# Pieces of the score maxima spread over all slots of a unit, and the maxima turned and stored in two halves

## The diff under test

The pieces of a unit are dealt over 20 slots. 32 of its 38 are done in slots 3 to 19 of the unit before, and the last 6 in slots 0 to 2 of the unit itself. The maxima of queries 0 to 511 are turned and stored in slot 12 of the unit before, those of queries 512 to 1023 in slot 3 of the unit itself. The scores wait for the first half at slot 0 and for the second at slot 6 (`SECOND_HALF_AT`), where chunk 2 of the queries begins. `qp`, `mx` and `nm` have the half as an outer dimension. In the projections, the last 38 pieces run ahead of attention as before, with two turns at their end, and the first loads of q and k for attention are spread over chunks 10 to 13, one between two stores, instead of issued in two bursts ahead of the stores of chunks 10 and 11.

```diff
-PIECES_AT = dict(enumerate((3, 3, 3, 3, 2, 2, 1, 2, 2, 3, 2, 2, 3, 2, 2, 3)))
-MAX_AT = 17
+NEXT_AT = dict(enumerate((1, 2, 2, 2, 1, 3, 1, 3, 2, 3, 1, 3, 2, 2, 1, 2, 1), 3))
+OWN_AT = {0: 2, 1: 2, 2: 2}
+MAX_EARLY_AT, MAX_LATE_AT = 12, 3
+SECOND_HALF_AT = LAST_OF_C[CH // QC - 1] + 1
+AHEAD = [("piece", m) for m in range(len(PIECES))] + [("max", 0), ("max", 1)]
...
-        self.qp = [sb(f"qp{b}", [KM, HPG, SEQ], F16) for b in range(2)]
+        self.qp = [sb(f"qp{b}", [KM, CPB, HPG, CH], F16) for b in range(2)]
-        self.mx = sb("mx", [P, HPG, QT])
+        self.mx = sb("mx", [P, CPB, HPG, TPC])
-        self.nm = sb("nm", [HPG * QT, 2, P], F16)
+        self.nm = sb("nm", [HPG * TPC, CPB, 2, P], F16)
...
-def store_max(sp, units, b):
+def store_max(sp, units, b, half):
     for part in range(2):
-        sp.dma_start(units.qp[b][KQ + part:KQ + part + 1, :, :], units.nm[:, part, :]).then_inc(units.nm_stored, 16)
+        sp.dma_start(units.qp[b][KQ + part:KQ + part + 1, half, :, :], units.nm[:, half, part, :]
+                     ).then_inc(units.nm_stored[half], 16)
...
+def turn_maxima(pe, units, out, half):
+    return pe.transpose(out[0:HPG * TPC, 0:P], units.mx[:, half].rearrange("p h i -> p (h i)"), units.ident[:, :])
...
+def negative_maxima(dve, units, src, v, half):
+
+    dve.tensor_scalar(units.nm[:, half, 0, :], src[0:HPG * TPC, 0:P], -1 / MS, None, ALU.mult
+                      ).then_inc(units.nm_hi[half], 1)
+    dve.wait_ge(units.nm_hi[half], v + 1)
+    dve.scalar_tensor_tensor(units.nm[:, half, 1, :], src[0:HPG * TPC, 0:P], -1 / MS, units.nm[:, half, 0, :],
+                             ALU.mult, ALU.subtract).then_inc(units.released, 1)
...
-                def first_units(part):
-
+                def first_units(n, m):
+
+                    part = 2 * (n - LOAD_CHUNK) + (m == 6)
+                    if part < 0 or m not in (2, 6):
+                        return
...
+                    if part < 2 * 2 * CPB:
+                        load_qk(sp, units, qk_parts, 0, part // (2 * CPB), part // 2 % CPB, part % 2 == 0)
...
+            if self.this and (u > 0 or self.before):
+                n = sum(NEXT_AT.values()) + sum(OWN_AT.get(kk, 0) for kk in range(k))
+                out += [(u, k, "piece", u, m) for m in range(n, n + OWN_AT.get(k, 0))]
             if self.this and (u < UNITS - 1 or self.after):
-                n = sum(PIECES_AT.get(kk, 0) for kk in range(k))
-                out += [(u, k, "piece", u + 1, m) for m in range(n, n + PIECES_AT.get(k, 0))]
-                if k == MAX_AT:
+                n = sum(NEXT_AT.get(kk, 0) for kk in range(k))
+                out += [(u, k, "piece", u + 1, m) for m in range(n, n + NEXT_AT.get(k, 0))]
+                if k == MAX_EARLY_AT:
                     out.append((u, k, "max", u + 1, 0))
+            if self.this and (u > 0 or self.before) and k == MAX_LATE_AT:
+                out.append((u, k, "max", u, 1))
...
-                        pe.wait_ge(max_ready, UNITS * i + unit + 1)
-                        last = turn_maxima(pe, units, pw[:, bank])
+                        if m == 0:
+                            early = next(n for n, it in enumerate(stage.work)
+                                         if it[2:] == ("piece", unit, FIRST_OF_SECOND - 1))
+                            pe.wait_ge(released, before + early + 1)
+                        else:
+                            pe.wait_ge(max_ready, UNITS * i + unit + 1)
+                        last = turn_maxima(pe, units, pw[:, bank], m)
...
-                        if k == 0:
-                            pe.wait_ge(nm_stored, 32 * v + 32)
+                        if k in (0, SECOND_HALF_AT):
+                            pe.wait_ge(nm_stored[int(k > 0)], 32 * v + 32)
```

More of the change, by code:

```diff
@@ L148 @@
 TAIL = WO_AT_LAST[-1] + WO_STORE + 1 - NS
-assert sum(PIECES_AT.values()) == len(PIECES)
+assert sum(NEXT_AT.values()) + sum(OWN_AT.values()) == len(PIECES)
 FIRST_OF_SECOND = next(m for m, (i, _half, _heads, _n) in enumerate(PIECES) if i >= TPC)
-AHEAD = [("piece", m) for m in range(len(PIECES))] + [("max", 0)]
+assert sum(n for k, n in NEXT_AT.items() if k < MAX_EARLY_AT) >= FIRST_OF_SECOND
+SECOND_HALF_AT = LAST_OF_C[CH // QC - 1] + 1
+AHEAD = [("piece", m) for m in range(len(PIECES))] + [("max", 0), ("max", 1)]
 KQ = 3 * HD
@@ L244, in __init__ @@
         self.work_done, self.released, self.max_ready = sem("work_done"), sem("released"), sem("max_ready")
-        self.nm_hi, self.nm_stored = sem("nm_hi"), sem("nm_stored")
+        self.nm_hi = [sem(f"nm_hi{half}") for half in range(CPB)]
+        self.nm_stored = [sem(f"nm_stored{half}") for half in range(CPB)]
 def load_qk(sp, units, qk_parts, i, u, c, q):
@@ L252, in load_qk @@
     for term, part in enumerate((0, 1, 0) if q else (0, 0, 1)):
-        sp.dma_start((units.qp if q else units.kp)[b][term * HD:(term + 1) * HD, :, c * CH:(c + 1) * CH],
+        rows = slice(term * HD, (term + 1) * HD)
+        sp.dma_start(units.qp[b][rows, c] if q else units.kp[b][rows, :, c * CH:(c + 1) * CH],
                      qk_parts[i, m, part].rearrange("(h r) t -> r h t", r=HD)[:, :, c * CH:(c + 1) * CH]
@@ L277, in score_piece @@
     for s, h in enumerate(heads):
-        last = pe.matmul(out[:, s * n:(s + 1) * n], units.qp[b][0:KQ, h, i * P:(i + 1) * P],
+        last = pe.matmul(out[:, s * n:(s + 1) * n], units.qp[b][0:KQ, i // TPC, h, i % TPC * P:(i % TPC + 1) * P],
                          units.kp[b][0:KQ, h, half_ * CH:half_ * CH + n], start=(s == 0), stop=not diagonal,
@@ L285, in score_piece @@
     return last
-def turn_maxima(pe, units, out):
-    return pe.transpose(out[0:HPG * QT, 0:P], units.mx[:, :, :].rearrange("p h i -> p (h i)"), units.ident[:, :])
+def turn_maxima(pe, units, out, half):
+    return pe.transpose(out[0:HPG * TPC, 0:P], units.mx[:, half].rearrange("p h i -> p (h i)"), units.ident[:, :])
 def piece_maximum(dve, units, src, m, number):
@@ L295, in piece_maximum @@
     hh = slice(heads[0], heads[-1] + 1)
-    out = units.mx[:, hh, qt] if qt < TPC else units.mx2[:, hh, qt - TPC, half_]
+    out = units.mx[:, 0, hh, qt] if qt < TPC else units.mx2[:, hh, qt - TPC, half_]
     dve.tensor_reduce(out, src[:, 0:n * len(heads)].rearrange("p (h n) -> p h n", n=n), AX_X, ALU.max
@@ L300, in piece_maximum @@
         dve.wait_ge(units.released, number)
[L301 to L309, removed]
+        dve.tensor_reduce(units.mx[:, 1], units.mx2[:, :, :, :], AX_X, ALU.max).then_inc(units.max_ready, 1)
+def negative_maxima(dve, units, src, v, half):
[4 more added lines that the diff above has]
+                             ALU.mult, ALU.subtract).then_inc(units.released, 1)
 def qkv_phase(nc, x, w_qvk, w_o, w1, w2, vectors, weights, units, qk_parts, v_parts):
@@ L316, in qkv_phase @@
     STAGE = 4
-    FIRST_PIECES = (3, 3, 3, 3, 3, 3, 3, 3, 4, 4, 4, 3)
+    FIRST_PIECES = (3, 3, 3, 3, 3, 3, 3, 3, 4, 4, 4, 4)
     LOAD_CHUNK = 10
@@ L475, in store_peeled @@
                         pieces(n, m)
+                        first_units(n, m)
                         if n == SCALE_CHUNK and m == 3:
@@ L493, in first_units @@
                             sp.wait_ge(s, 16 * (QK // STAGE) * CPB + START)
[L494 to L498, removed]
+                    if part < 2 * 2 * CPB:
+                        load_qk(sp, units, qk_parts, 0, part // (2 * CPB), part // 2 % CPB, part % 2 == 0)
+                    elif part == 2 * 2 * CPB:
                         sp.wait_ge(v_stored, 16 * CPB + START)
@@ L525, in _ @@
                             load(2 * i + e + 2, e)
-                        if 2 * i + e >= LOAD_CHUNK:
-                            first_units(2 * i + e - LOAD_CHUNK)
                         store_peeled(i, e)
-                sp.wait_ge(units.released, len(AHEAD))
-                store_max(sp, units, 0)
+                for half in range(CPB):
+                    sp.wait_ge(units.released, len(PIECES) + half + 1)
+                    store_max(sp, units, 0, half)
                 for n in range(2):
@@ L535, in _ @@
                 sp.wait_ge(v_stored, 16 * NCH + START)
-                sp.wait_ge(units.nm_stored, 32)
+                for half in range(CPB):
+                    sp.wait_ge(units.nm_stored[half], 32)
             @block.gpsimd
@@ L641, in first_maxima @@
                         else:
-                            negative_maxima(dve, units, pt[:, at % 2], 0)
+                            negative_maxima(dve, units, pt[:, at % 2], 0, piece)
                 bias, th, wr, wi = (weights.vec[:, n, :] for n in range(4))
@@ L880, in first_item @@
                     else:
-                        pe.wait_ge(units.max_ready, 1)
-                        last = turn_maxima(pe, units, pt[:, at % 2])
+                        if piece == 0:
+                            pe.wait_ge(units.released, FIRST_OF_SECOND)
+                        else:
+                            pe.wait_ge(units.max_ready, 1)
```

(11 more changed lines are left out.)

## The computation

```python
def attn(h, Wqvk, Wo):                 # h = layernorm(x), 8 x 1024 x 512; 16 heads of 32
    q, v, k = split((h @ Wqvk).reshape(b, s, 3, 16, 32))
    scores = einsum('bshi,bthi->bsth', q, k) + causal_mask
    weights = softmax(scores / sqrt(512), axis=2)
    return einsum('bsth,bthi->bshi', weights, v).reshape(b, s, 512) @ Wo
x = x + layernorm(attn(layernorm(x), Wqvk, Wo))
x = x + layernorm(ffn(layernorm(x), W1, b1, ..., W2, b2))      # 512 -> 2048 -> 512, with sin and relu
```

## Where the time went without the edit

| | before |
|---|---|
| median of 3 executions | 3409.79 us (3408.65 to 3410.0) |
| the profiled execution's own time | 3411.96 us |
| its span | 3410.2 us |
| mean granted TensorE clock, share of full | 0.977 |
| TensorE matmul busy | 3194.2 us (94%) |
| VectorE busy | 2246.6 us (66%) |
| ScalarE busy | 2066.2 us (61%) |
| GpSimd busy | 1324.5 us (39%) |
| the reductions of the pieces, L297 | 1178 in the page's group, 730.0 us busy, 657 ns each |
| attention, by the engines' activity | about 602 to 2003 us |

### One profiled run, no edit

How to read it: one execution, slowest core, us unless ns; L and a number is a source line. 1 busy time by engine, 2 the same in 40 slices (tenths; PEclk the granted TensorE clock), 3 DMA queues, 4 the chain that set the end, 5 groups by cost and what they waited for, 6 DMA issues and landing times. The chain is left out here.

```text
span 3410.2 us, 76837 instructions
## 1 busy us (share of the span) xinstructions
PE 3194.2 (94%) x29988; PEld 1862.5 (55%) x29988; DVE 2246.6 (66%) x4217; ACT 2066.2 (61%) x2451; POOL 1324.5 (39%) x703
## 2 busy tenths in 40 slices
PE   6999998899899898989899979999999999999998
PEld 3444443666667676767666754444444444444443
DVE  5655455777777676767677745666666666666665
ACT  2323332988979797979798855555555555555554
POOL 1000000898979797989798960000000000000000
PEclk8999999999999999999999989999999999999999
DMA  4564852122222222222222231000000000000000
GB/s 139 183 216 146 246 188 95 46 65 80 66 84 63 85 59 88 66 79 67 76 77 73 66 110 57 25 25 25 25 25 25 25 25 25 25 25 25 25 25 25
DMA packets 193086, 246.67 MB, mean 72 GB/s; under 512 B 15936, under 2 KB 134912, under 8 KB 190592
## 3 DMA queue, kind: packets, MB, share of 16 engines
q1 hardware_dynamic: 192768, 242.24, 22.6%
HBM read 148.87 MB, written 92.80 MB: 71 GB/s over the span
## 5 line engine op out<-in xcount | busy, mean ns | idle before, releaser
L1338 POOL TENSOR_TENSOR a_prob_lo<-a_prob,a_prob_hi 128x2048 f16<-128x2048 f32 (+2 forms) x448 | 1191.8, 2690 | 175.8 <-ACT a_prob_hi L1244 174.3
L297 DVE TENSOR_REDUCE u_mx<-a_pw 128x4 f32<-128x512 f32 (+1 forms) x1178 | 730.0, 657 | 157.6 <-PE a_pw L283 118.8
L1234 ACT ACTIVATE a_prob<-a_pst,a_lift,w_exp_scale 128x1024 f32<-128x1024 f32 (+1 forms) x640 | 709.2, 1123 | 198.5 <-PE a_pst L1171 101.9
L1244 ACT ACTIVATE a_prob_hi<-a_prob 128x2048 f16<-128x2048 f32 (+2 forms) x448 | 583.4, 1302 | 0.0
L1655 ACT ACTIVATE f_hidden_work<-f_ph,w_turn,w_fold 128x512 f32<-128x512 f32 x256 | 199.1, 778 | 586.2 <-PE f_ph L1701 585.7
L1701 PE MATMUL f_ph<-f_xT,f_w 128*128 128x512 f16 x2304 | 528.7, 380 | 0.0
L1722 PE MATMUL f_py<-f_w,f_act 128*128 128x512 f16 x2280 | 523.3, 380 | 0.2
L1198 PE MATMUL a_acc<-u_vt,a_prob_hi 128*128 128x33 f16 x9216 | 466.5, 179 | 47.0 <-POOL a_prob_lo L1338 26.8
L1198 PEld LDWEIGHTS a_acc<-u_vt,a_prob_hi 128*128 128x128 f16 x9216 | 432.9, 97 | 127.8 <-DVE a_o L1275 27.9
L1171 PE MATMUL a_pst<-u_qp,u_kp 98*128 98x256 f16 (+1 forms) x2560 | 463.9, 267 | 37.4 <-issue 21.6
L215 POOL TENSOR_TENSOR s_ve<-s_mv,s_eps 128x4 f32<-128x4 f32 x31 | 8.8, 285 | 1245.6 <-DVE s_mv L201 1245.6
(11 more groups left out here) (182 smaller groups left out, 4031.8 us busy)
## 6 DMA issues: line engine op xcount, KB each, us to landing
qk_parts<-q_stage SPq DMA_DIRECT2D x128, 256.0 KB, 3.5
u_qp<-qk_parts SPq DMA_DIRECT2D x192, 128.0 KB, 2.7
u_kp<-qk_parts SPq DMA_DIRECT2D x192, 128.0 KB, 2.8
v_parts<-q_vstage SPq DMA_DIRECT2D x16, 1056.0 KB, 5.3
u_vt<-v_parts SPq DMA_DIRECT2D x32, 528.0 KB, 4.3
q_x<-in_L_attn_h_dram SPq DMA_DIRECT2D x16, 1024.0 KB, 10.2
q_raw<-in_L_ffn_W_dram SPq DMA_DIRECT2D x16, 1024.0 KB, 8.2
u_xr<-in_L_attn_h_dram SPq DMA_DIRECT2D x64, 256.0 KB, 3.0
```

The costliest lines, as they stand in the source:

```text
L297: dve.tensor_reduce(out, src[:, 0:n * len(heads)].rearrange("p (h n) -> p h n", n=n), AX_X, ALU.max).then_inc(units.released, 1)
L1234: act.activation(prob[:, k % PR, :, off:QC], pst[:, k % 2, :, off:QC], ACT.Exp, scale=exp_scale, bias=lift[:, :]).then_inc(exp_done, 1)
L1244: act.activation(prob_hi[:, first % HR:first % HR + steps, :, off:QC], prob[:, first % PR:first % PR + steps, :, off:QC], ACT.Copy).then_i ...
L1338: pool.tensor_tensor(prob_lo[:, first % HR:first % HR + steps, :, off:QC], prob[:, first % PR:first % PR + steps, :, off:QC], prob_hi[:, f ...
```

## On the chip

New time over old: 0.9842, so faster.

| | before | after |
|---|---|---|
| median | 3409.22 us (4 runs) | 3354.86 us (3354.61 to 3356.95, 4 runs) |
| ratio, 95% interval | | 0.9842 [0.9825, 0.9859] |
| span of the profiled execution | 3410.2 us | 3352.8 us |
| mean granted TensorE clock | 0.977 | 0.984 |
| TensorE matmul busy | 3194.2 us (94%) | 3167.8 us (94%) |

The two traces put it in two places. Attention starts 12.9 us earlier, and from its first exponential to its last it is 45.6 us shorter; what follows is 1.1 us longer.

What follows compares the result with a forecast made beforehand. The prediction took TensorE, though not alone, as closest to the limit in attention. From 3410 us, 25 us of waits won back and 6 us of added work summed to -19 us, so 3391 us, range 3368 to 3412.

Steps and rivals of the forecast that it cites:

- The direction: Whole kernel: faster by over 0.2% at chance 0.68, within 0.2% at 0.17, slower at 0.15.
- What bounds attention: Attention, 600 to 1960 us: TensorE closest to the limit, not alone; work moves from dense slots 0-3 to thin 16-19.
- I expect about half of the 50.4 us back, 25 us: Attention: of TensorE's 50.4 us of waits for maxima before pieces and transposes, about half vanish, 25 us won.
- +6 us for one more transpose and two more operations: Each of 32 units: one more transpose, two more 0.28 us VectorE operations, about 0.2 us of path a unit, 6 us.
- The danger of the late half: Slots 3 to 6: late maxima miss slot 6, TensorE stops about 1 us a unit, only 15 us won, about 3427 us.
- The prediction's 3.6 us: Late half's chain from slot 3 to landing, about 3.6 us; three slots are 5 to 6 us, fitting by some 1.5.

## Afterwards

### Why the prediction was wrong

It forecast 3391 us, 19 us won, in a range of 3368 to 3412; measured were 3354.86 us and 54.4 us won. The direction held, and the mechanism in attention in part; of the sum one term was priced too low by its method and one was missing. Of the 36 us by which the result lies under the forecast, about 27 are attention's (45.6 us won there instead of 19) and 9 to 12 the missing term's. In what follows a piece is one block of scores that TensorE makes and VectorE reduces to find the row maxima, 38 of them a unit; a unit has 20 slots, one exponential of ScalarE each, and four units make a batch.

- **What bounds attention: held in part.** The prediction said that work moves from dense slots to thin ones. The main cause of the measured gain is that dealing of the pieces: with the rest of the change kept, but the pieces and the late turn of the maxima put back where they ran before, the kernel takes 3402.2 us instead of 3354.9, 47 us. Per batch of four units, 5.44 of 6.04 us are won in slots 0 to 3, where 12 pieces a unit became 7, and slots 16 to 19 took in 6 pieces at no cost (37.51 us before, 37.12 after).
- **"I expect about half of the 50.4 us back, 25 us": the step that failed.** It priced the relief by TensorE's waits for maxima, as if a piece cost only the wait for its reduction. 36.3 of those 50.4 us did vanish, yet attention became 45.6 us shorter. A move out of a saturated stretch saves the waits and also the work itself, since the stretch that takes it in is bounded by another engine and has room. Slots 0 to 3 of units without projection tiles fell to 6.25 us, beside 6.06 us of ScalarE's own work; slots 16 to 19 stay at 8.48 us in the first three units of a batch, where ScalarE is busy throughout. The price stood in ScalarE's waits for scores: 195.8 us over attention before and 151.2 after, 44.6 us less. The prediction named 101.9 us of them and didn't use them in its sum, and nearly half of them (89.8 us, for the scores of diagonal blocks) it did not have.
- **Which of a piece's two costs is saved: open in part.** With each reduction at 408 instead of 657 ns and the pieces where they ran before, the kernel wins 30 us, so VectorE's time counts. With half of the matmul columns in each piece it wins nothing clear (ratio 0.9989 [0.9973, 1.0004]), because slots with projection tiles lost to a clock at half rate. In slots 0 to 3 of units 2 and 3, which have neither tiles nor more than 0.2 us at half rate, the shorter reductions win 0.47 us, the narrower matmuls 1.45 and the change 1.87. So neither cost alone accounts for them, and TensorE's own work, for which the prediction had no term, looks like the larger. In units 0 and 1 the split stays open.
- **"+6 us for one more transpose and two more operations": of the right sign, its size open.** With the pieces dealt as before, the kernel with both halves is 3.6 us longer in attention than the one with the spread loads alone; 3.3 us by the medians, within their noise.
- **The loads in the projections: missing from the sum.** The prediction priced only attention. Spreading the 24 first loads between stores takes 9.4 us off by itself (3398.9 us, ratio 0.997 [0.9958, 0.9981]). Before, 12 loads went out ahead of the stores of a chunk, the stage buffers were not freed, and TensorE was busy 14.04 of 20 us; after, 20.00 of 20.
- **The danger of the late half: small.** The prediction feared that the late maxima would not be in place by slot 6, at 1 us a unit. The stores of the split maxima land in 2.1 us (median; 1.9 before the change), and TensorE's waits for them in attention are 6.7 us in 8 waits, 1.3 us at most, seven of them in the last unit of a batch. So the chain mostly fits between slots 3 and 6, which are 5.6 to 6.6 us apart. The prediction's 3.6 us leaves out the transpose that it lists; with 0.27 us for it the terms come to about 3.8.
- **A number passed over, and not the cause.** The profile before showed a granted clock of 0.75 and 0.91 where pieces were missing and then crowded. Time at half rate in attention fell from 94 to 52 us with the change. But in slots 0 to 3, where the gain is, it went from 18 to 23 us, and it left slots 16 to 19 (63 to 14 us), which became only 0.39 us a batch shorter. So the clock explains little of the gain.

The Trainium skill, "Perfetto Trace Analysis", section "Identifying the Most-Contended Engine", warns that the share of time in which matmuls are busy is no good measure of how close a kernel is to roofline. The two traces agree as far as they go: TensorE's matmuls are busy 94% before and 94% after, across a gain of 1.6%.

### What to carry to other kernels

Background work that is threaded through a pipeline should be dealt by which engine bounds each slot, not evenly and not early. Here five pieces a unit moved out of the first four slots won 46 us of attention when the last slots, bounded by ScalarE, took them in, and 20 us when most of them went to the middle slots; eleven moved out won 36 us, as the last slots were then filled past their room. Find the engine that does one operation a slot, and price a change by what that engine waits for, over the whole phase and not over a window that cuts it differently in the two kernels; the waits of the busiest engine showed 26 of 46 us. Price each hunk of a diff in its own phase: a burst of loads ahead of the stores that free a buffer was a stall of 6 us.

### What the runs showed of the hardware

- Less work on TensorE lowered its clock and made other slots slower: with half of the pieces' columns the clock was at half rate for 149 us of attention instead of 94, and the slot with a projection tile took 4.50 us at a granted clock of 0.62 instead of 2.67 at 1.00. In the three slots ahead of that one TensorE was busy 5.36 of 6.83 us, and 6.07 of 7.06 us in the kernel that kept its clock. The Trainium skill, "TensorE: Matmul & The Clock Gate", section "What's actually happening", states that the gate follows how busy TensorE has recently been; by that rule a lighter TensorE can lose its clock, and these rows agree.
- Slots 18 and 19 with no pieces fell to half rate in units 1 and 2 of a batch (1.7 and 3.0 us a batch there, on average); with pieces in them they held full rate. In unit 3, slot 19 stayed partly at half rate, with 3.8 us before and 2.3 after.
- A burst of 12 loads of 128 KB delayed the stores behind it by their issue more than by their transfer. The loads held SyncE for 8 us, and the first store went out at 379.66 us instead of 370.56. From issue to landing a store took 9.1 us in 370 to 385 us with the burst and 8.4 without it; over 350 to 540 us the medians are 4.7 and 3.5.
